# Context rows transposed in 32x32 squares on VectorE and reassembled through DRAM, with the low part on GpSimd and the preparing block merged into the attention block

## What was changed

The weights' transposes, the constants and x's statistics move from the block ahead into the first pair's steps. From step 9 of the first pair on, TensorE no longer transposes the context. VectorE transposes 32x32 squares of the loaded rows into `squares`, 3 steps to a unit; SyncE stores a unit to a DRAM tensor in four transfers (one for each group of 32 partitions) and fetches it back as `cT_in`, with the squares in their final places. ScalarE rounds `cT_in` to `cT_hi`, and GpSimd, not VectorE, subtracts for `cT_lo`. The context buffers are four of 6 rows for each partition, not two of 12, with their last 32 partitions zeroed first; a step's keys are made for 128 rows, not 125.

```diff
+Q = 32
+NR = P // Q
+UJ = 3
+UC = 2 * UJ
+NU = B * SC // UC
...
-        cT_hi, cT_lo = sb("cT_hi", [P, 2, 2, DC, SP_], F32R), sb("cT_lo", [P, 2, 2, DC, SP_], F32R)
+        cT_hi, cT_lo = sb("cT_hi", [P, 2, 2, DC, P], F32R), sb("cT_lo", [P, 2, 2, DC, P], F32R)
+        squares = [sb(f"squares{i}", [P, DC * NR, UC, Q]) for i in range(2)]
+        cT_in = [sb(f"cT_in{i}", [P, DC * NR, UC, Q]) for i in range(2)]
...
+        def by_hand(p, j):
+            return isinstance(p, int) and p == 0 and j < 3 * UJ
+        def turned_rows(j):
+            c = 2 * (j % UJ)
+            return cT_in[j // UJ % 2][:, :, c:c + 2, :].rearrange("p n c s -> p c n s")
+        def squared(t, j):
+            return t[:, j % 2].rearrange("p c k (m s) -> p c (k m) s", m=NR)
+        def wait_turned(eng, p, j):
+            if j % UJ == 0:
+                u = j // UJ
+                eng.wait_ge(fetched[u % 2], p * 32 + (u - 1) // 2 * 16)
...
         @block.sync
-            with sp.Fori(1, NP) as p:
-                for h in range(2):
-                    done = p * JP + (h + 1) * NJ - JP
-                    sp.wait_ge(clo_done, done)
-                    sp.wait_ge(t_done, done)
-                    load_batch(sp, ctx_in[h], dram["ctx_2048"][p * 2 + h], ctx_loaded[h])
+            def store_turned(p, u, fetched_before):
+                sp.wait_ge(turned, p * JP + u * UJ - 2 * UJ)
+                to = dram["ctxT"][p * 4 + u].rearrange("(n c) m s -> c n m s", c=Q)
+                for m in range(NR):
+                    if m == 2 and fetched_before:
+                        sp.wait_ge(lo_done, p * JP + u * UJ - UJ)
+                    sp.dma_start(to[:, :, m], squares[u % 2][m * Q:(m + 1) * Q].rearrange("p n c s -> p n (c s)")).then_inc(stored, 16)
+            def fetch_turned(p, u):
+                sp.wait_ge(stored, p * 256 + u * 64 - 128)
+                sp.dma_start(cT_in[u % 2][:, :, :, :].rearrange("p (k m) c s -> p k (m c s)", k=DC),
+                             dram["ctxT"][p * 4 + u].rearrange("(k p) m s -> p k (m s)", p=P)).then_inc(fetched[u % 2], 16)
+            def load_next(p, u):
+                sp.wait_ge(clo_done, p * JP + u * UJ - JP + 2 * UJ)
+                load_rows(p * 2 + (u + 1) // 2, (u + 1) % 4, slice(0, UC), ctx_loaded[(u + 1) % 4])
...
+            with sp.Fori(1, NP - 1) as p:
+                for u in range(4):
+                    load_next(p, u)
+                    store_turned(p, u, True)
+                    fetch_turned(p, u)
...
         @block.gpsimd
+            def context_low(p, j):
+                p, j = p + j // JP, j % JP
+                pool.wait_ge(hi_done, p * JP + j + 1)
+                pool.wait_ge(lo_done, p * JP + j)
+                nc.gpsimd.tensor_tensor(squared(cT_lo, j), turned_rows(j), squared(cT_hi, j), ALU.subtract).then_inc(lo_done, 1)
             def body(p, first, last):
                 for j in range(JP):
-                    row_low(p, j)
+                    if not (last and j + AHEAD_T >= JP) and not (first and j + AHEAD_T < 3 * UJ):
+                        context_low(p, j + AHEAD_T)
+                    if not (last and j + AHEAD_K >= JP):
+                        row_low(p, j + AHEAD_K)
...
         @block.tensor
             def body(p, first, last):
                 for j in range(JP):
-                    if not (last and j + AHEAD_T >= JP):
+                    if by_hand(p, j + AHEAD_T):
                         transpose_context(p, j + AHEAD_T)
...
+                    if first:
+                        for i in W_AT.get(j, ()):
+                            turn_weight(i)
...
         @block.scalar
             def context_high(p, j):
...
-                act.wait_ge(t_done, J + 1)
+                if by_hand(p, j):
+                    act.wait_ge(t_done, J + 1)
+                else:
+                    wait_turned(act, p, j)
...
-                nc.scalar.activation(cT_hi[:, j % 2], t_view(j), ACT.Copy).then_inc(hi_done, 1)
+                if by_hand(p, j):
+                    nc.scalar.activation(cT_hi[:, j % 2], t_view(j), ACT.Copy).then_inc(hi_done, 1)
+                else:
+                    nc.scalar.activation(squared(cT_hi, j), turned_rows(j), ACT.Copy).then_inc(hi_done, 1)
...
         @block.vector
+            def turn_squares(p, j):
+                p, j = p + j // JP, j % JP
+                u, c = j // UJ, 2 * (j % UJ)
+                wait_context(dve, p, j)
+                if j % UJ == 0 and not (isinstance(p, int) and p * 4 + u < 5):
+                    dve.wait_ge(stored, p * 256 + u * 64 - 256)
+                for i in range(2):
+                    last = nc.vector.transpose(squares[u % 2][:, :, c + i, :],
+                                               ctx_in[u][:, c + i, :].rearrange("p (n s) -> p n s", s=Q))
+                last.then_inc(turned, 1)
...
             def body(p, first, last):
                 for j in range(JP):
...
-                    if not (last and j + AHEAD_T >= JP):
+                    if by_hand(p, j + AHEAD_T):
                         context_low(p, j + AHEAD_T)
...
                     if not (last and j + 1 >= JP):
                         feature_low(p, j + 1)
+                    for n in {0: (7, 8), 2: (7,)}.get(j % UJ, ()):
+                        if not (last and j + n >= JP) and not by_hand(p, j + n):
+                            turn_squares(p, j + n)
...
+        dram["ctxT"] = nc.dram_tensor("ctxT", (NU, D, NR, UC * Q), F32, kind="Internal").ap()
```

More of the change, by code:

```diff
@@ L52, in split_matmul @@
     return nc.tensor.matmul(out, lhs[1], rhs[0], start=False, stop=stop)
[L55 to L94, removed]
-                for h in range(2):
[L96 to L170, removed]
-            dve.wait_ge(w_transposed, W_K + 1)
-            nc.vector.tensor_copy(mem["wk_hi"][:, :, :], ps_w[W_K % 2][:, :, :]).then_inc(wk_high, 1)
-            dve.wait_ge(wk_high, 1)
-            nc.vector.tensor_tensor(mem["wk_lo"][:, :, :], ps_w[W_K % 2][:, :, :], mem["wk_hi"][:, :, :],
-                                    ALU.subtract).then_inc(w_copied[W_K % 2], 1)
-            row_statistics(nc, dve, mem["xs"], bn, mem["mean_var"], stats_step, x_loaded, X_PARTS)
-            nc.vector.tensor_scalar(var_eps[:, :], mem["mean_var"][:, :, 1], LN_EPS, None, ALU.add).then_inc(stats_ready, 1)
-            dve.wait_ge(bg_loaded, 16)
-            nc.vector.tensor_scalar(mem["half_bg"][:, :], bg_in[:, :], 0.5, None, ALU.mult)
-            dve.wait_ge(root_ready, 1)
-            nc.vector.reciprocal(mem["rstd"][:, :], var_eps[:, :])
@@ L184, in row_statistics @@
[L184 to L189, removed]
-    dve.wait_ge(step, NP)
-    for t in range(NP):
-        last = nc.vector.bn_aggr(mean_var[:, t, :], bn[:, t, :])
-    last.then_inc(step, 1)
-    dve.wait_ge(step, NP + 1)
 def linear_attention(nc, mem, dram):
@@ L204, in pb @@
             return ctx.enter_context(nc.psum_tensor(name, shape, dt))
+        mem["spent"] = []
         def sem(name):
-            return ctx.enter_context(nc.semaphore(name))
+            mem["spent"].append(ctx.enter_context(nc.semaphore(name)))
+            return mem["spent"][-1]
+        W_SRC = [dram["L0_xattn_Wkv"][0:D], dram["L0_xattn_Wkv"][D:2 * D], dram["L0_xattn_Wq"], dram["L0_xattn_Wg"],
+                 dram["L0_xattn_Wo"]]
+        W_DST = [None, mem["wvT"], mem["wqT"], mem["wgT"], mem["woT"]]
+        W_AT = {1: (1,), 2: (2,), 5: (3, 4)}
+        STATS_AT = {4: range(0, 5), 5: range(5, 10), 6: range(10, NP)}
+        w_nat = sb("w_nat", [P, 5, DC, D])
+        bn = sb("bn", [P, NP, 6])
+        var_eps = sb("var_eps", [P, NP])
+        bg_in = sb("bg_in", [P, DC])
+        x_zeroed, x_loaded = sem("x_zeroed"), sem("x_loaded")
+        live_zeroed, slot_zeroed = sem("live_zeroed"), sem("slot_zeroed")
+        w_loaded = [sem(f"w_loaded{i}") for i in range(5)]
+        first_part, row_pad = sem("first_part"), sem("row_pad_zeroed")
+        turned, stored = sem("squares_turned"), sem("ctxT_stored")
+        fetched = [sem(f"ctxT_fetched{i}") for i in range(2)]
+        bg_loaded = sem("bg_loaded")
+        mask_steps, ident_ready, ones_ready = sem("mask_steps"), sem("ident_ready"), sem("ones_ready")
+        w_turned, w_copied = sem("w_turned"), sem("w_copied")
+        stats_step, stats_ready, root_ready = sem("stats_step"), sem("stats_ready"), sem("root_ready")
+        wk_high, w_zeroed, half_ready = sem("wk_high"), sem("w_zeroed"), sem("half_bg_ready")
+        FULL = F2 // P
         ctx_in = mem["ctx_first"]
-        cT_hi, cT_lo = sb("cT_hi", [P, 2, 2, DC, SP_], F32R), sb("cT_lo", [P, 2, 2, DC, SP_], F32R)
+        cT_hi, cT_lo = sb("cT_hi", [P, 2, 2, DC, P], F32R), sb("cT_lo", [P, 2, 2, DC, P], F32R)
+        squares = [sb(f"squares{i}", [P, DC * NR, UC, Q]) for i in range(2)]
+        cT_in = [sb(f"cT_in{i}", [P, DC * NR, UC, Q]) for i in range(2)]
         ek = sb("ek", [SP_, 2, 2, D])
@@ L266, in over_pairs, with wait_context, load_weight, load_rows @@
```

(175 more changed lines are left out.)

33 lines of the change are left out of this document (20 added, 13 removed).

## The computation

```python
def _L0_xattn_ref(query, kv, Wq, Wg, bg, Wkv, Wo):        # kv = ctx_2048, (32, 1500, 256), float32
    q = query @ Wq.T                                       # query = layernorm(x), (32, 56, 256)
    gate = sigmoid(query @ Wg.T + bg)
    k, v = split(kv @ Wkv.T, 2, axis=-1)
    q, k = feature_map(q), feature_map(k)                  # where(x > 0, x + 1, exp(x)), 16 heads of 16
    kv_summary = einsum('bhsd,bhse->bhde', k, v)
    k_sum = k.sum(axis=-2)
    z = 1.0 / (einsum('bhld,bhd->bhl', q, k_sum)[..., None] + 1e-6)
    attn = einsum('bhld,bhde->bhle', q, kv_summary) * z
    return (attn * gate) @ Wo.T

x = x + _L0_xattn_ref(layernorm(x), ctx_2048, ...)         # the stage that the change is in
x = x + _L0_ffn_ref(layernorm(x), ...)                     # mixture of experts
x = x + _L1_xattn_ref(layernorm(x), ctx_2048, mask)        # softmax attention over the same context
x = x + _L1_ffn_ref(layernorm(x), w1, w2, w3)
```

## The kernel as it stood

| | before |
|---|---|
| median of 3 runs | 1603.57 us (1602.93 to 1610.49) |
| the profiled execution's own time / span | 1604.84 us / 1603.1 us |
| TensorE (PE) busy, whole span | 1480.4 us (92%) |
| VectorE (DVE) / ScalarE (ACT) / GpSimd (POOL) busy | 1141.2 (71%) / 1046.4 (65%) / 555.2 us (35%) |
| stretch 400 to 720 us, inside the linear attention: PE, DVE, ACT, POOL busy | 320.00, 207.28, 254.81, 100.46 of 320.00 us |
| the same stretch: granted TensorE clock, DMA share, DMA rate | 1.00, 0.26, 67 GB/s |
| first 25 us: PE busy, DMA share | 5.28 us, 0.95 |

### Its profile

The page is one execution under the profiler, slowest core; times in us unless marked ns, Lnnn a source line. Parts: engine busy times, 40 slices in busy tenths (PEclk is TensorE's granted clock), DMA queues, the critical chain, the costliest instruction groups (busy, mean ns, idle before and its releaser), DMA issues. The chain is left out here.

```text
span 1603.1 us, 35806 instructions
## 1 busy us (share of the span) xinstructions
PE 1480.4 (92%) x11911; PEld 1322.3 (82%) x11911; DVE 1141.2 (71%) x2718; ACT 1046.4 (65%) x2153; POOL 555.2 (35%) x862
## 2 busy tenths in 40 slices
PE   3999999999999999999646999999997899999995
PEld 2999999999999999999545999999994466555562
DVE  3666666666666666666497999999974677777775
ACT  2878777877877787787435777777753344444441
POOL 1233323333332333333154444444433333333321
PEclk9999999999999999999856999999998999999997
DMA  9222213222221232221016767676755666667730
GB/s 209 60 58 77 73 42 77 77 56 59 77 72 43 77 77 54 61 77 39 13 58 213 237 199 244 200 243 203 239 146 142 145 163 156 158 166 182 175 91 9
DMA packets 79863, 190.18 MB, mean 119 GB/s; under 512 B 7347, under 2 KB 55819, under 8 KB 75819
## 3 DMA queue, kind: packets, MB, share of 16 engines
q1 hardware_dynamic: 70555, 174.43, 39.2%
q0 software_dynamic: 3552, 9.70, 3.1%
q10 hardware_dynamic: 5712, 5.51, 1.0%
HBM read 180.18 MB, written 9.44 MB: 118 GB/s over the span
## 5 line engine op out<-in xcount | busy, mean ns | idle before, releaser
L283 POOL TENSOR_TENSOR ctx_lo<-ctx_first,ctx_hi 125x512 fp32r<-125x512 f32 x192 | 232.9, 1213 | 538.6 <-ACT ctx_hi L446 538.6
L519 DVE TENSOR_TENSOR cT_lo<-ps_t,cT_hi 128x500 fp32r<-128x500 f32 x192 | 129.7, 675 | 149.0 <-ACT cT_hi L430 146.8
L50 PE MATMUL ps_k<-wk_hi,cT_hi 128*125 128x256 f32 x768 | 232.1, 302 | 2.0 <-DVE cT_lo L519 2.0
L50 PE MATMUL ps_g<-ctx_hi,fk_hi 125*128 125x258 f32 x768 | 218.2, 284 | 1.1 <-DVE fk_lo L532 1.1
L52 PE MATMUL ps_g<-ctx_hi,fk_lo 125*128 125x258 f32 x768 | 217.1, 283 | 0.0
L51 PE MATMUL ps_g<-ctx_lo,fk_hi 125*128 125x258 f32 x768 | 216.9, 282 | 0.0
L51 PE MATMUL ps_k<-wk_lo,cT_hi 128*125 128x256 f32 x768 | 216.6, 282 | 0.0
L52 PE MATMUL ps_k<-wk_hi,cT_lo 128*125 128x256 f32 x768 | 215.7, 281 | 0.0
L526 DVE SCALAR_TENSOR_TENSOR fk<-ps_k,ek 125x512 f32<-125x512 f32 x192 | 131.8, 686 | 62.9 <-ACT ek L438 62.9
L1032 POOL CAST wo_hi<-wo 128x256 fp32r<-128x256 f32 x231 | 109.7, 479 | 175.2 <-PE ps_h L52 175.1
L1148 ACT ACTIVATE ex_h<-ps_h,bias 128x256 f32<-128x256 f32 x231 | 109.9, 476 | 74.4 <-PE ps_h L52 68.6
(11 more groups left out here) (305 smaller groups left out, 4187.6 us busy)
## 6 DMA issues: line engine op xcount, KB each, us to landing
ctx_first<-in_ctx SPq DMA_DIRECT2D x32, 1344.0 KB
wi<-in_L_ffn_Wi SPq DMA_DIRECT2D x21, 1408.0 KB, 7.6
wo<-in_L_ffn_Wo SPq DMA_DIRECT2D x21, 1408.0 KB, 9.2
ctx_second<-in_ctx SPq DMA_DIRECT2D x24, 896.0 KB
c_ctx<-in_ctx SPq DMA_DIRECT2D x24, 896.0 KB
rows_out<-ex_y ACTq DMA_DIRECT2D x21, 256.0 KB, 7.5
ctx_first<-in_ctx SPq DMA_DIRECT2D x32, 156.0 KB
c_mask<-in_mask_BxS_bk SPq DMA_DIRECT2D x32, 93.8 KB, 6.8
```

The costliest lines, as they stand in the source:

```text
L50: nc.tensor.matmul(out, lhs[0], rhs[0], start=start, stop=False)
L283: nc.gpsimd.tensor_tensor(mem["ctx_lo"][:, j % 3, :, 0:D], rows(j), mem["ctx_hi"][:, j % 3, :, 0:D], ALU.subtract).then_inc(clo_done, 1)
L519: nc.vector.tensor_tensor(cT_lo[:, j % 2], t_view(j), cT_hi[:, j % 2], ALU.subtract).then_inc(lo_done, 1)
```

## Measured

Slower: a run takes 7.8% more time than it did.

The changed kernel took 1730.76 us (median of 4 runs, 1729.96 to 1732.55) against 1603.57 us: a ratio of 1.078, 95% interval 1.075 to 1.082. It is slower by 127 us. The profiled execution has a span of 1729.1 us.

A forecast was written before the change was run, and what follows sets the result against it. The prediction took a three-step loop through the DRAM store and fetch to bound the linear attention. 1604 us plus 82 us lost in the loop minus 20 us from the merge gave 1666 us; it predicted 1665 us, range 1550 to 1760.

The forecast's parts named there:

- TensorE paces before, and the transposes hold it 0.43 us a step: In the linear attention TensorE's list sets the pace at 3.92 us a step; transposes hold its queue 0.43 us of it.
- the 79 us: TensorE's time in the linear attention for transposes dropped from about 183 steps, saved if nothing else binds.
- Merging the preparing block gains about 20 us: The merge starts the linear attention earlier than 30.2 us, for an estimated gain of 20 us.
- VectorE trades evenly, GpSimd doubles, neither fills a step: In attention steps VectorE swaps a 0.68 us subtraction for two 0.3 us transposes; GpSimd, 31% busy, about doubles; neither fills a step.
- The round trip is near 9.8 us: Storing a unit to DRAM and fetching it: 3.6 and 2.9 us of transfer, plus some 1.6 us overhead each.
- The loop is 13.1 us, against 11.8 us before: Store, fetch, cT_hi, fk_hi, fk_lo and four transposes close over three steps; 61 units lose 1.35 us each, 82 us.
- The way to the other side: Store issue and completion overlap, store plus fetch at most 7.2 us, TensorE paces, near 1505 us; chance of faster 0.28.
- DMA traffic fits: In the linear attention traffic per unit triples to 2.3 MB, about 8.7 us, which fits but leaves little room.

## Looking back

### Why the prediction had the direction right and the size wrong

The main cause of the slowdown is shown: in the changed kernel the store to DRAM and the fetch back close a loop over three steps, through ScalarE's and VectorE's in-order lists, and the loop takes 14.0 us where three steps took 11.67 us before. Over 45 units of the changed kernel the mean round trip (10.08 us) and the mean of the engine pieces between two round trips (cT_hi, fk_hi, fk_lo and the four transposes, 3.87 us) add up to the whole 13.96 us of a unit. When each unit was fetched from other data without waiting for its store, with traffic as large, the kernel took 1561.8 instead of 1730.8 us. When only the order of two ScalarE instructions was swapped, so that the wait for the fetch no longer held the next unit's turning, it took 1620.0 us. TensorE's lower granted clock is no rival: TensorE has no piece in this loop, and with the low part back on VectorE the clock was 0.94 instead of 0.91 with the same time.

- **TensorE paces before, and the transposes hold it 0.43 us a step: right for the kernel before.** TensorE was busy 320 of 320 us. But none of the 79 us could be collected: in the changed kernel TensorE is busy 271.6 of 320 us. What TensorE alone would have gained was not measured.
- **Merging the preparing block gains about 20 us: right by itself, not in the changed kernel.** With the merge alone the kernel took 1581.3 us, 22 us less than before by the medians. In the changed kernel the head start was 22.5 us at the first key features and 8.5 us at the first pair's gate; with the merge alone 19.6 us were left there. Getting the round trip going took about 11 us, which the forecast put at nothing.
- **VectorE trades evenly, GpSimd doubles, neither fills a step: right in the main.** Transposes took 0.41 us each in the groups, not 0.3, so two of them are 0.82 us for a subtraction of 0.68. GpSimd's busy time for a step rose from 1.21 to 2.43 us. With the low part put back on VectorE the kernel took 1728.7 us, no different.
- **The round trip is near 9.8 us: nearly right.** It took 10.08 us in the mean over 45 units. The forecast had 5.2 us for the store and 4.5 us for the fetch, each with some 1.6 us of issue, start and completion, which no row of the kernel before shows. The trace has 5.3 us from the end of the turning to the issue of the fetch, and 4.8 us in the mean (4.2 to 5.5) from there to ScalarE's read.
- **The loop is 13.1 us, against 11.8 us before: this is the step that failed, as a size.** It was 14.0 us in the mean, against 11.67 us. The engine pieces were forecast at 3.3 us and took 3.87 us, mostly because the fk_lo in the loop took 1.33 to 1.41 us and not 0.68, and four transposes took 1.41 us, not 1.2. The round trip added the other 0.3 us. So a unit lost 2.2 to 2.3 us and not 1.35. From the first pair's gate to the last, 60 units lost 133 us where the forecast had 82 us for 61; that is 51 us. The head start at the first gate was 8.5 us and not 20, which is 11.5 us more. Together they are 63 of the 65 us between 1666 and 1731 us.
- **The way to the other side (with a round trip of at most 7.2 us TensorE paces again, near 1505 us): missed by the same term.** The condition did not come in the changed kernel. In the kernel that did not wait for its stores the round trip was 7.02 us in the mean, but with 3.9 us of engine pieces the loop was still 10.9 us of a unit of 11.05 us, and ScalarE still waited for the fetch in 46 of 57 units. That kernel took 1561.8 us with TensorE busy 310 of 320 us.
- **DMA traffic fits: right.** The share was 0.61, and 0.76 in the faster kernel without the wait for the store.

The collisions that lengthened fk_lo were left out of the forecast's sum. The Trainium skill, page "SBUF — State Buffer", section "SBUF: two separate sides", says of the port pair that VectorE and GpSimd share that it is "an exclusive lock, not a bandwidth split", also for VectorE operations with two SBUF inputs, against a GpSimd operation that reads SBUF. The traces agree: with GpSimd's second subtraction beside it fk_lo went from 680 to 1111 ns in the mean, and with the low part back on VectorE it was 679 ns again. Which instructions meet matters as much as how many there are: with only ScalarE's two instructions swapped, GpSimd did the same work and fk_lo took 738 ns. In the changed kernel the collision lengthened a piece of the loop, but moving the subtraction to VectorE put as much into the loop, in the mean, as it took out.

The Trainium skill, same page ("SBUF — State Buffer"), section "The DMA setup-cost knee", gives a roughly fixed 2 us for each transfer, "mostly completion latency". The trace agrees in kind: the fetch of 768 KB took a median of 4.7 us to land, of which its bytes at the 270 GB/s seen in the kernel before would be 2.9 us (an estimate), and in one round read from the timeline the wait for the stores ended 2.6 us after the last was issued. A store and a fetch in series pay such a time twice.

### What to carry to other kernels

When work moves from the pacing engine to a detour, compare two times before counting what the pacing engine saves: the detour's latency plus the engine pieces that stand behind it in order, and the time of the steps that it may span. No engine busy above 0.85, and one short wait for a DMA in every unit, were the sign of such a loop here. Then look at which instruction the wait holds back: here a swap of two neighbours in ScalarE's list gave 111 us. More distance than three steps between the turning and the read is the thing to plan for; no run here tried it. For the pieces in the loop take durations under the new load, not those of the kernel before.

### What the runs showed of the hardware

A VectorE transpose of 128x256 float32 in 32x32 squares took 398 ns in the median (393 to 445 ns). A step needs two of them, as against 0.43 us of TensorE's queue for its four 125x125 transposes. VectorE operations of one tensor input were lengthened beside GpSimd's subtraction too: the normalisation xn of 128x256 float32 took 406 ns in the median before and 1123 ns after, and 405 ns with the low part on VectorE. GpSimd's subtraction of half the elements took 736 ns in the median where all took 1292 ns, both with ScalarE's swap.

The granted TensorE clock was 0.91 to 0.92 in the stretches where TensorE's waits for GpSimd's cT_lo lasted up to 4.1 us, but 1.00 in the kernel with the swap, where from 90 to 720 us none lasted over 1.6 us. In the changed kernel's trace TensorE once waited 2.0 us for cT_lo until 403.81 us, and from 405.2 to 408.2 us the granted clock was 0.50, the level of 1.2 GHz; its matmuls took 0.42 us there and 0.28 us before and after.
